# Row maxima negated by VectorE and moved by DMA from 128 partitions into one row; query tiles of every fourth query

**Profile.** One profiled execution on the slowest core, in us unless ns is written; L12 is line 12 of the kernel. 1 busy time (PEld: TensorE's weight loads), 2 busy tenths in 40 slices (PEclk: granted clock), 3 DMA queues, 4 the chain that ended last, 5 costly groups with the idle time before them and its releaser, 6 DMA issues.

```text
span 1474.5 us, 25492 instructions
## 1 busy us (share of the span) xinstructions
PE 1379.2 (94%) x7910; PEld 1022.5 (69%) x7910; DVE 1175.9 (80%) x2472; ACT 713.6 (48%) x1574; POOL 1212.0 (82%) x1336
## 2 busy tenths in 40 slices
PE   1479999999999999999999999999999999999996
PEld 0356677776867777686777677676867777686775
DVE  7677878888888888878888888888788888876662
ACT  3445545545454544545454554545454554545441
POOL 7648888889888888988888898888888888987773
PEclk9689999999999999999999999999999999999998
DMA  4031232122223222222222123222222322222220
GB/s 127 0 79 49 64 87 69 54 74 72 69 61 81 69 65 63 73 78 55 78 73 72 52 73 83 62 66 73 71 54 72 84 65 62 66 69 55 55 58 29
DMA packets 73557, 98.07 MB, mean 67 GB/s; under 512 B 12752, under 2 KB 40144, under 8 KB 73424
## 3 DMA queue, kind: packets, MB, share of 16 engines
q1 hardware_dynamic: 73424, 96.45, 24.8%
HBM read 37.16 MB, written 8.65 MB: 31 GB/s over the span
## 4 chain that ended last, share of the span: by engine, by line
PE 60%; POOL 21%; DVE 10%; issue 5%; ACT 2%; DMA 1%; POOLq 0%; SPq 0%; ACTq 0%; DVEq 0%
PE m L871 29%; PE po L1032 10%; POOL key_sum L518 10%; PE mx L971 5%; PE st L999 5%; PE st L1000 4%; PE m L1046 2%; POOL h_norm L537 2%; POOL h_norm L535 2%; DVE inv_den L794 2%; POOL hq L483 2%; PE m L983 1%; DVE row_max L723 1%; DVE xn L819 1%; POOL h_norm L483 1%
## 5 line engine op out<-in xcount | busy, mean ns | idle before, releaser
L608 ACT ACTIVATE probs<-st 128x512 f32<-128x512 f32 x512 | 284.2, 594 | 321.8 <-PE st L1000 321.8
L518 POOL TENSOR_TENSOR key_sum<-key_sum,probs 128x512 f32<-128x512 f32 x256 | 328.8, 1284 | 36.7
L723 DVE TENSOR_REDUCE row_max<-mx 128x1 f32<-128x512 f32 x512 | 322.7, 671 | 1.2 <-PE mx L971 0.6
L1032 PE MATMUL po<-probs,lat_tok 128*64 128x512 f32 x1024 | 233.8, 599 | 0.0
L999 PE MATMUL st<-q_hi,lat 128*128 128x512 f32 x512 | 217.0, 424 | 0.7 <-ACT probs L608 0.5
L1000 PE MATMUL st<-q_lo,lat 65*128 65x512 f32 x512 | 202.6, 396 | 0.0
L971 PE MATMUL mx<-lat,q_hi 128*128 128x512 f32 x512 | 175.5, 417 | 11.3 <-DMA q_hi<-qp_hi 5.3
L616 ACT ACTIVATE hid<-m 128x352 f32<-128x352 f32 x128 | 59.4, 464 | 245.5 <-PE m L871 245.5
L871 PE MATMUL m<-wgu_hi,xt_hi 128*128 128x352 f32 x512 | 168.4, 329 | 4.1 <-DVE lat L830 0.8
L871 PE MATMUL m<-wgu_hi,xt_lo 128*128 128x352 f32 x512 | 165.8, 324 | 0.0
L871 PE MATMUL m<-wgu_lo,xt_hi 128*128 128x352 f32 x512 | 165.7, 324 | 0.0
(11 more groups left out here) (179 smaller groups left out, 3329.3 us busy)
## 6 DMA issues: line engine op xcount, KB each, us to landing
q_hi<-qp_hi SPq DMA_DIRECT2D x256, 128.0 KB, 2.3
q_lo<-qp_lo SPq DMA_DIRECT2D x128, 128.0 KB, 2.4
inv_b<-inv_rows SPq DMA_DIRECT2D x128, 128.0 KB, 2.9
x_in<-in_L_attn_x_dram SPq DMA_DIRECT2D x64, 128.0 KB, 2.3
acc<-in_L_attn_x_dram SPq DMA_DIRECT2D x64, 128.0 KB, 2.1
out_dram<-acc SPq DMA_DIRECT2D x32, 256.0 KB, 2.6
q_lo<-neg_max SPq DMA_DIRECT2D x128, 2.0 KB
inv_rows<-inv_den SPq DMA_DIRECT2D x64, 4.0 KB
```

The source lines that it names most:

```text
L518: pool.tensor_tensor(total, first, last, ALU.add).then_inc(sum_step, 1)
L608: act.activation(probs[:, t.c % 2, kc, :], st[kc % 2][:, :], ACT.Exp).then_inc(exp_done, 1)
L723: dve.tensor_reduce(row_max[:, u.c % 2, qc:qc + 1], mx[qc % 2][:, :], AX.X, ALU.max).then_inc(mx_taken, 1)
L1032: last = pe.matmul(po[v * R:(v + 1) * R, :], lat_tok[:, s.c % 2, kc, 0:R], probs[:, v, kc, :], start=(kc == 0), stop=(kc == CH - 1))
```

**Timings so far.**

| what | before |
|---|---|
| time, median of 3 runs | 1476.88 us |
| span of the profiled execution | 1474.5 us |
| TensorE (PE) busy | 1379.2 us, 94% |
| GpSimd (POOL) busy | 1212.0 us, 82% |
| VectorE (DVE) busy | 1175.9 us, 80% |
| ScalarE (ACT) busy | 713.6 us, 48% |
| DMA queue 1 | 73424 packets, 96.45 MB, 24.8% of 16 engines |

**Computes.**

```python
q = (xn @ Wq.T).reshape(b, t, 8, 64)
kv_latent = xn @ Wkv_down.T
k = (kv_latent @ Wk_up.T).reshape(b, t, 8, 64)
v = (kv_latent @ Wv_up.T).reshape(b, t, 8, 64)
scores = einsum('bqhd,bkhd->bhqk', q, k) * 64 ** -0.5
attn = softmax(scores, axis=-1)
attn_out = einsum('bhqk,bkhd->bqhd', attn, v).reshape(b, t, 512) @ Wo.T
h = silu(fp4_linear(xn, w_gate)) * fp4_linear(xn, w_up)
out = x + attn_out + fp4_linear(h, w_down)
```

**Modification.** VectorE writes each maximum negated. The DMA reads `row_max` itself, 4 values from each of 128 partitions, and writes them one after the other into the row of `q_lo`, so that column 4p + c of the row holds what partition p has for tile c. So that this is the order of the queries, tile c is made of queries c, c + 4, c + 8 and so on: the stationary operand of the query scores is read with a step of 4. The turn by TensorE, the copy by ScalarE, `neg_max` and two semaphores are gone. VectorE's first maximum of a slot waits until the DMA of two heads before has read the same half of `row_max`.

```diff
# SyncE
-                    sp.wait_ge(neg_done, u.n(1, 1))
-                    sp.dma_start(q_lo[R:R + 1, u.c % QH, :].bitcast(F32), neg_max[:, u.c % 2, :].bitcast(F32)).then_inc(neg_placed[u.c % 2], 16)
+                    sp.wait_ge(mx_taken, u.n(CH, CH))
+                    with nc.allow_non_contiguous_dma(reason="one row from a column of each query tile"):
+                        sp.dma_start(q_lo[R:R + 1, u.c % QH, :].bitcast(F32).rearrange("o (p c) -> o p c", p=P), row_max[:, u.c % 2, :]).then_inc(neg_placed[u.c % 2], 16)
# ScalarE
-                u = t.plus(1)
-                if u.within(SLOTS):
-
-                    act.wait_ge(mt_psum, u.n(1, 1))
-
-                    if u.over(2).any(16):
-                        act.wait_ge(neg_placed[u.c % 2], u.over(2).n(16))
-                    act.activation(neg_max[:, u.c % 2, :], m2[0:CH, NB * P:(NB + 1) * P], ACT.Copy, scale=-1.0).then_inc(neg_done, 1)
# VectorE, max_rows
-                    dve.tensor_reduce(row_max[:, u.c % 2, qc:qc + 1], mx[qc % 2][:, :], AX.X, ALU.max).then_inc(mx_taken, 1)
+                    if qc == 0 and u.over(2).any(16):
+                        dve.wait_ge(neg_placed[u.c % 2], u.over(2).n(16))
+                    dve.tensor_reduce(row_max[:, u.c % 2, qc:qc + 1], mx[qc % 2][:, :], AX.X, ALU.max, negate=True).then_inc(mx_taken, 1)
# TensorE, turned_taken
-                if t.plus(1).within(SLOTS):
-                    pe.wait_ge(neg_done, t.n(1, 2))
# TensorE, query_scores
-                    pe.matmul(mx[qc % 2][:, :], q_hi[:, u.c % QH, qc * P:(qc + 1) * P], lat[:, s.c % 2, :],
+                    pe.matmul(mx[qc % 2][:, :], q_hi[:, u.c % QH, qc:T:CH], lat[:, s.c % 2, :],
# TensorE, turn
-                if w.within(SLOTS):
-                    pe.wait_ge(mx_taken, w.n(CH, CH))
-                    pe.transpose(m2[0:CH, NB * P:(NB + 1) * P], row_max[:, w.c % 2, :], ident[:, :]).then_inc(mt_psum, 1)
```

More of the change, by code:

```diff
@@ L146, in transformer_layer @@
         row_max = sb("row_max", [P, 2, CH])
-        neg_max = sb("neg_max", [CH, 2, P], F32R)
         inv_den = sb("inv_den", [P, 2, T // 2])
@@ L224, in transformer_layer @@
         mx_taken = sem("mx_taken")
-        mt_psum = sem("mt_psum")
-        neg_done = sem("neg_done")
         neg_placed = [sem(f"neg_placed{b}") for b in range(2)]
@@ L970, in query_scores @@
                         pe.wait_ge(mx_taken, u.n(CH, qc - 1))
-                    pe.matmul(mx[qc % 2][:, :], q_hi[:, u.c % QH, qc * P:(qc + 1) * P], lat[:, s.c % 2, :],
+                    pe.matmul(mx[qc % 2][:, :], q_hi[:, u.c % QH, qc:T:CH], lat[:, s.c % 2, :],
                               start=True, stop=True).then_inc(mx_psum, 1)
             def turn(t):
-                u, w = t.plus(-2), t.plus(1)
-                if u.within(SLOTS) or w.within(SLOTS):
+                u = t.plus(-2)
+                if u.within(SLOTS):
                     m2_free(t.plus(-1))
-                if u.within(SLOTS):
                     pe.wait_ge(hq_done, u.n(1, 1))
@@ L1039, in weights_sum @@
                 if m is not None:
-                    if t.plus(-2).within(SLOTS) or t.plus(1).within(SLOTS):
+                    if t.plus(-2).within(SLOTS):
                         turned_taken(t)
```

**Forecast.** The prediction took TensorE to bound the kernel. Removing the turn was to save 128 x 0.11 us = 14 us, less a fifth to a quarter, so 11 us, giving 1466 us, within 1456 to 1479.

**After the run.** The kernel needs nearly the same time, 0.32% more.

The kernel after takes 1481.65 us, the median of 5 runs (1480.89 to 1483.76), against 1477.89 us before (5 runs, 1475.17 to 1479.99). The ratio is 1.0032, with a 95% interval of 1.0020 to 1.0045: slower by 3.8 us, where 11 us less were forecast.

What follows compares the result with a forecast made beforehand.

Steps and rivals of the forecast that it cites:

- TensorE bounds the kernel: Where the change acts, TensorE was said to limit the time: busy 94% of the span, 295.5 of every 300 us mid-run.
- the turn of the row maxima: TensorE operation between the turns of hq and the scores; removing it was to save 128 x 0.11 us = 14 us.
- a fifth to a quarter of these 14 us does not arrive: Deduction for TensorE's waits, chiefly for GpSimd's sums of the keys; 11 us of the saving were to remain.
- what is added is hidden: VectorE's negated maximum at its old 671 ns, the 16-byte DMA gather and the every-fourth-column weight load were to add no time.
- the weight load of the query scores, read at every fourth query: Load before each query-score matmul: 189 ns, with about 0.23 us of cover from a 512-column matmul.
- The rival: Strided weight load takes 0.33 us, exposing 0.1 us in 512 matmuls: 51 us, about 1514 us; slower by over 0.3%: 0.14.

**Why the prediction was wrong.**

The forecast was 11 us less; 3.8 us more were measured. The main cause is the weight load of the query scores. Read at every fourth query, in steps of 16 bytes, it takes 310 ns in place of 188, and this shows in the 152 of 255 pairs whose first load stands behind a matmul of only 128 or 256 columns. With the strided load put alone into the kernel before, the time rose by 11.2 us.

**That TensorE bounds the kernel, and the turn of the row maxima lies on its path with 0.11 us a slot: right.** In both kinds of slot the second matmul behind the turns starts 0.106 to 0.109 us earlier after the change, 13.8 us over 128 slots.

**That a fifth to a quarter of these 14 us does not arrive, so that 11 us stay: the term was mis-sized.** With all of the change but the strided load the kernel took 1469.98 us, 7.4 us less than before. Nearly half of the 14 us was lost to other waits: in the traces TensorE stood 6.1 us longer for VectorE ahead of the query projection and 3.4 us longer for GpSimd's key sums, and over all its waits 8.0 us longer. The forecast counted the waits for GpSimd only. The wait for VectorE's product that reads the PSUM bank m1, which TensorE may write again only after it, came to 6.1 us in 30 short waits in the profile before, and had no term.

**That what is added is hidden: right for two of three additions.** VectorE's maximum took 670 ns in place of 671, and the DMA from 128 partitions, though it has 16 bytes a piece, landed in 2.0 us with no one waiting for it.

**That the weight load of the query scores, read at every fourth query, shows 189 ns and has about 0.23 us of cover under a 512-column matmul: this step failed, and it turned the sign.** The 189 ns were those of the contiguous load; the strided one took 310 ns. The cover was read off a place where a 512-column matmul stands ahead, and it was taken for all 512 loads. It holds there: behind a key score the interval from the matmul ahead to the second of the pair stayed at 476 ns, and when only the second tile of each pair, always behind such a matmul, was read with the step, the kernel took 1470.03 us, 0.05 us from the same kernel with contiguous tiles. But in 152 pairs the matmul ahead has 128 or 256 columns, and there the interval grew by 112 to 122 ns, 17.6 us in all. Of these about 11 us reached the time.

**The rival, that the load takes 0.33 us and exposes 0.1 us in each of 512 matmuls, 51 us: the right mechanism with the wrong count.** The load took 0.31 us and the exposed part was 0.112 to 0.122 us, but in 152 loads, not 512. The forecast gave 0.14 to any slowdown over 0.3%. No row of before had a strided weight load, so neither the 189 ns of the forecast nor the 0.33 us of the rival rested on a measurement, and that the latter came close is luck.

The Trainium skill (Advanced Engine Details and Errata, "SBUF Cachelines") tells of 16-byte lines and says "Need at least two hits on a cacheline to absorb SRAM access latency". The loads agree with the two hits: with a step of two float32 words, two hits in a line, the load took 195 ns, and with a step of four, one hit in a line, 310 ns. That the latency of the memory is the reason, no run here shows.

One cause stays argued: that the time lost between local and measured sums went into longer and shorter waits. With the turn removed and contiguous loads, 8.0 us more of waits and a span 5.8 us shorter make the 13.8 us; with the strided load alone, 6.4 us less of waits leave 11.2 of the 17.6 us, the median of the runs, but the span of that trace rose by 14.8 us. The waits are read from one trace each, and no run removed them.

**What to carry to other kernels.**

A layout change that rids TensorE of an instruction can put its price into a weight load, so look at the step of every stationary operand that it touches: in float32 a step of two words was nearly free here, and one of four cost 0.12 us wherever the load was exposed. Whether the long load was exposed went by the columns of the matmul ahead of it, place by place in the instruction order, and not by the matmul that uses it. And here, with TensorE 98% busy and GpSimd 86% in the middle of the run, about half to two thirds of a change on TensorE's path reached the time, in both directions (7.4 of 13.8 us and 11.2 of 17.6 us, by medians of 4 to 7 runs).

**What the runs showed of the hardware that was not expected.**

- A 128 x 128 float32 weight load took 188 ns with contiguous words, 195 ns with a step of 2 words and 310 ns with a step of 4 (medians of 512 loads of one trace each).
- Behind a matmul of 256 columns, whose successor starts 119 ns after it, the long load moved the second matmul of the pair back by 112 ns; behind one of 512 columns (about 235 ns to the successor) by 0 to 8 ns. From the first of these the long load needs about 0.23 us between two matmuls, an estimate (119 + 112 ns), although the profile shows it as 310 ns. The cover under 512 columns is thus just enough.
- A DMA that gathers 16 bytes from each of 128 partitions into one row of one partition landed in 2.0 us, no later than the 128 KB transfers that SyncE issues (2.3 us for `q_hi`).
